# Scores and exponentials of two head groups in one step on TensorE, and PV in five parts

## The edit

A step of TensorE's program now issues one S chunk of group t and one E chunk of group t-2 together. The E chunk is of a head in the other half of the array; for that `p_at` now puts the head with the lowest bit flipped into a chunk of `PT`. From the fifth chunk on each chunk has two parts, and they alternate: S wide, E wide, S narrow, E narrow. PV, which was four blocks by key tile with three of them in a row, is now five parts: the first key tile is cut into columns 0 to 256 and 256 to 512, and one part stands after every two S and E chunks. At the start, the scores of the first group are issued one chunk at a time, and `q`, `k` and `v` of the last batch stand after chunks 5, 6 and 7.

```diff
--- before.py
+++ after.py
@@ -265,13 +265,14 @@
 
         def p_at(hh, kblk):
 
+            across = hh ^ 1
             if kblk == 0:
-                return hh * 512, 512
+                return across * 512, 512
             if kblk == 1:
-                return (4 + hh) * 512, 384
+                return (4 + across) * 512, 384
             if kblk == 3:
-                return (4 + hh) * 512 + 384, 128
-            return (8 + hh % 2) * 512 + hh // 2 * 256, 256
+                return (4 + across) * 512 + 384, 128
+            return (8 + across % 2) * 512 + hh // 2 * 256, 256
 
         def e_bank(j, c):
 
@@ -281,32 +282,27 @@
 
 
 
-        EVEN = "S0 E0 S1 E1 V0 M S2 E2 V1 V2 V3 S3 E3 S4 E4"
-        ODD = "S0 E0 Y S1 E1 V0 M S2 E2 V1 V2 V3 S3 E3 S4 E4"
-        LAST = "S0 E0 Y S1 E1 V0 M S2 E2 YT V1 V2 V3 S3 E3 PROJ S4 E4"
+        EVEN = "S0 S1 V0 S2 S3 V1 M S4 S5 V2 S6 S7 V3 S8 S9 V4"
+        ODD = "S0 S1 V0 Y S2 S3 V1 M S4 S5 V2 S6 S7 V3 S8 S9 V4"
+        LAST = "S0 S1 V0 Y S2 S3 V1 M S4 S5 YT V2 S6 S7 PROJ V3 S8 S9 V4"
         STEPS = [order.split() for order in (EVEN, ODD, EVEN, LAST)]
 
-        LATER = {"S": 0, "E": 2, "V": 3, "M": 1, "Y": 4, "YT": QUADS, "PROJ": QUADS}
+        V_PARTS = ((0, 0, 256), (0, 256, 512), (1, 128, 512), (2, 256, 512), (3, 384, 512))
+
+        LATER = {"S": 0, "V": 3, "M": 1, "Y": 4, "YT": QUADS, "PROJ": QUADS}
 
         def later(what):
             return LATER[what.rstrip("0123456789")]
 
 
         BANKS = 4
-
-        def chunks_of(what):
-
-            n = int(what[1:])
-            return 2 * n, 2 * n + 1
-
-        TURNS = [(j, turn) for j in range(QUADS) for what in STEPS[j] if what[0] not in "EV"
-                 for turn in ([f"S{c}" for c in chunks_of(what)] if what[0] == "S" else [what])]
+        TURNS = [(j, what) for j in range(QUADS) for what in STEPS[j] if what[0] != "V"]
         assert len(TURNS) % BANKS == 0
 
         def before_part(j, what):
 
             after = STEPS[j][STEPS[j].index(what):]
-            return min(chunks_of(w)[0] for w in after if w[0] == "S")
+            return min(int(w[1:]) for w in after if w[0] == "S")
 
 
         END = {(QUADS - 1, "M"): 0, (1, "Y"): 1, (QUADS - 1, "Y"): 0, (QUADS - 1, "YT"): 0}
@@ -842,48 +838,40 @@
                 w = (i + 1) * P
                 return pe.matmul(dst, rows_of(qb, hh, j, ROWS)[:, i * P:w], rows_of(kb, hh, j, ROWS)[:, 0:w])
 
-            def s_pair(b, j, n):
-
-                t = 4 * b + j
-                if n == 0:
-                    pe.wait_ge(qk_in[j], 64 * (b + 1))
-                c, _ = chunks_of(f"S{n}")
-                if n < 2:
-                    for g in range(2):
-                        s_tile(take_bank(b, j, f"S{c + g}"), c + g, j, 3).then_inc(s_done, 1)
-                    return
-                wide, hh = (384, c - 4) if n < 4 else (256, 0)
-                banks = []
-                for g in range(2):
-                    banks.append(take_bank(b, j, f"S{c + g}"))
-                    s_tile(banks[g][:, 0:wide], hh + g, j, wide // P - 1)
-                for g in range(2):
-                    s_tile(banks[g][:, wide:512], hh + g + (0 if n < 4 else 2), j, 512 // wide - 1 if n == 4 else 0
-                           ).then_inc(s_done, 1)
-
-            def e_pair(b, j, n):
-
-                t = 4 * b + j
-                if n == 0:
-                    pe.wait_ge(m_in[j], 32 * (b + 1))
-
-                def part(c, hh, kblk):
-                    off, w = p_at(hh, kblk)
-                    off -= c * 512
-                    return pe.matmul(e_bank(j, c)[:, off:off + w], rows_of(kb, hh, j, ROWS + 3)[:, kblk * P:(kblk + 1) * P],
-                                     rows_of(qb, hh, j, ROWS + 3)[:, kblk * P:])
-
-                pieces = ((0,), (0,), (1, 3), (1, 3), (2, 2))[n]
-                for m, kblk in enumerate(pieces):
-                    for g in range(2):
-                        c = 2 * n + g
-                        if m == 0:
-
-                            need(pe, exp_done, E_CHUNKS * t + c - (1 if j % 2 == 0 and c < 2 else 2))
-                        hh = (c % 4) if n < 4 else g + 2 * m
-                        last = part(c, hh, kblk)
-                        if m == len(pieces) - 1:
-                            last.then_inc(e_done, 1)
+            def scores(s_at, e_at, c):
+
+                wide = 512 if c < 4 else 384 if c < 8 else 256
+                if s_at:
+                    b, j = s_at
+                    if c == 0:
+                        pe.wait_ge(qk_in[j], 64 * (b + 1))
+                    bank = take_bank(b, j, f"S{c}")
+                    last = s_tile(bank[:, 0:wide], c % 4 if c < 8 else c - 8, j, wide // P - 1)
+                    if c < 4:
+                        last.then_inc(s_done, 1)
+                if e_at:
+                    b2, j2 = e_at
+                    t = 4 * b2 + j2
+                    if c == 0:
+                        pe.wait_ge(m_in[j2], 32 * (b2 + 1))
+
+                    need(pe, exp_done, E_CHUNKS * t + c - (1 if j2 % 2 == 0 and c < 2 else 2))
+
+                    def e_part(hh, kblk):
+                        off, w = p_at(hh, kblk)
+                        off -= c * 512
+                        return pe.matmul(e_bank(j2, c)[:, off:off + w],
+                                         rows_of(kb, hh, j2, ROWS + 3)[:, kblk * P:(kblk + 1) * P],
+                                         rows_of(qb, hh, j2, ROWS + 3)[:, kblk * P:])
+
+                    across = c % 4 ^ 1 if c < 8 else c - 8 ^ 1
+                    last = e_part(across, c // 4)
+                    if c < 4:
+                        last.then_inc(e_done, 1)
+                if s_at and c >= 4:
+                    s_tile(bank[:, wide:512], c % 4 if c < 8 else c - 6, s_at[1], 0 if c < 8 else 1).then_inc(s_done, 1)
+                if e_at and c >= 4:
+                    e_part(across if c < 8 else across + 2, 3 if c < 8 else 2).then_inc(e_done, 1)
 
             def max_transposes(b, j):
                 t = 4 * b + j
@@ -894,18 +882,20 @@
                                         nmax_p[:, i, :, :, :].rearrange("p g m s -> p (g m s)"), ident_b[:, :])
                 last.then_inc(mT_done, 1)
 
-            def pv(b, j, kblk):
+            def pv(b, j, n):
 
                 t = 4 * b + j
-                if kblk == 0:
+                kblk, lo, hi = V_PARTS[n]
+                if n == 0:
                     pe.wait_ge(vst_ok, t + 1)
                     if j % 2 == 0:
                         need(pe, y_evac, pair(b, j))
                 pe.wait_ge(p_masked, 4 * t + (1, 2, 4, 4)[kblk])
                 for hh in range(4):
                     off, w = p_at(hh, kblk)
-                    last = pe.matmul(y_ps[32 * hh:32 * hh + 32, kblk * P:], v_st[:, j % 2, kblk, hh, :],
-                                     PT[:, j % 2, off:off + w], start=(kblk == 0 and j % 2 == 0),
+                    off -= kblk * P
+                    last = pe.matmul(y_ps[32 * hh:32 * hh + 32, lo:hi], v_st[:, j % 2, kblk, hh, :],
+                                     PT[:, j % 2, off + lo:off + hi], start=(n == 0 and j % 2 == 0),
                                      stop=(kblk == NT - 1 and j % 2 == 1))
                 if kblk == NT - 1:
                     last.then_inc(pv_done, 1)
@@ -932,19 +922,23 @@
                     last = pe.matmul(bank[:, i * P:(i + 1) * P], yT[:, i * P:(i + 1) * P], wproj[:, :])
                 last.then_inc(proj_done, 1)
 
-            PARTS = {"S": s_pair, "E": e_pair, "V": pv, "M": max_transposes, "Y": y_transposes,
+            PARTS = {"V": pv, "M": max_transposes, "Y": y_transposes,
                      "YT": proj_transposes, "PROJ": proj}
 
             def attention(b, steps=range(QUADS)):
                 for j in steps:
                     for what in STEPS[j]:
                         at, part = back(b, j, later(what)), what.rstrip("0123456789")
+                        if part == "S":
+                            if at or back(b, j, 2):
+                                scores(at, back(b, j, 2), int(what[1:]))
+                            continue
                         if at is None:
                             continue
                         if part in ("YT", "PROJ"):
                             PARTS[part](at[0])
                         else:
-                            PARTS[part](*at, *([int(what[1:])] if part in "SEV" else []))
+                            PARTS[part](*at, *([int(what[1:])] if part == "V" else []))
 
             for s in range(B - 1):
                 up(0, s)
@@ -965,22 +959,23 @@
...
-            s_pair(0, 0, 0)
+            scores((0, 0), None, 0)
+            scores((0, 0), None, 1)
...
-            s_pair(0, 0, 2)
+            scores((0, 0), None, 4)
             transposes(1, B - 1)
-            q(B - 1)
-            s_pair(0, 0, 3)
-            k(B - 1)
-            v(B - 1)
-            s_pair(0, 0, 4)
+            for c in range(5, S_CHUNKS):
```

(20 more changed lines are left out.)

## The program it belongs to

```python
qkv = x @ w_attn + b_attn
q, k, v = jnp.split(qkv, 3, axis=-1)
...
q, k, v = (heads(q), heads(k), heads(v))
scale = 1.0 / np.sqrt(hd).astype(np.float32)
attn = jnp.einsum('bhqd,bhkd->bhqk', q, k) * scale
causal = jnp.tril(jnp.ones((Tt, Tt), dtype=bool))
attn = jnp.where(causal, attn, -jnp.inf)
attn = jax.nn.softmax(attn, axis=-1)
y = jnp.einsum('bhqk,bhkd->bhqd', attn, v)
y = y.transpose(0, 2, 1, 3).reshape(Bb, Tt, C)
return y @ w_proj + b_proj
```

## The kernel as it stood

| | |
|---|---|
| median of 3 runs | 257.76 us (256.06 to 261.01) |
| the profiled execution | 255.93 us, span 254.2 us |
| TensorE matmuls busy | 215.1 us (85%) |
| VectorE busy | 203.7 us (80%) |
| ScalarE busy | 143.4 us (56%) |
| GpSimd busy | 106.7 us (42%) |
| chain that ended last, by engine | TensorE 59%, VectorE 18%, issue 10%, GpSimd 5% |

### One profiled run, no edit

One profiled execution on the slowest core, in us unless ns is written; L12 is line 12 of the kernel. 1 busy time (PEld: TensorE's weight loads), 2 busy tenths in 40 slices (PEclk: granted clock), 3 DMA queues, 4 the chain that ended last, 5 costly groups with the idle time before them and its releaser, 6 DMA issues.

```text
span 254.2 us, 5703 instructions
## 1 busy us (share of the span) xinstructions
PE 215.1 (85%) x1602; PEld 111.3 (44%) x1602; DVE 203.7 (80%) x779; ACT 143.4 (56%) x255; POOL 106.7 (42%) x204
## 2 busy tenths in 40 slices
PE   0799995968588988888988898898889788999994
PEld 0666864644213332332523333433333333459664
DVE  5799999898999699789588989898897876737811
ACT  2174461614457587576566767676775668680540
POOL 3452481917355574355053344235333464903000
PEclk9999999999955698897779979997997979999999
DMA  6624002658332025024012022012100005200411
GB/s 202 188 99 165 3 0 78 221 175 286 113 126 62 6 63 178 16 84 159 10 62 64 2 64 63 7 59 62 52 14 0 6 3 168 85 0 3 165 41 41
DMA packets 21054, 20.31 MB, mean 80 GB/s; under 512 B 2086, under 2 KB 19884, under 8 KB 21036
## 3 DMA queue, kind: packets, MB, share of 16 engines
q1 hardware_dynamic: 20208, 19.57, 24.5%
q10 hardware_dynamic: 828, 0.53, 0.7%
HBM read 12.52 MB, written 7.37 MB: 78 GB/s over the span
## 4 chain that ended last, share of the span: by engine, by line
PE 59%; DVE 18%; issue 10%; POOL 5%; ACT 3%; DMA 2%; DVEq 0%; SPq 0%; POOLq 0%; ACTq 0%
PE PS L907 18%; DVE PS L1135 11%; PE PS L843 9%; PE PS L797 8%; PE PS L779 8%; PE PS L873 6%; DVE nmax L1135 5%; ACT PT L689 2%; DMA x_sb<-in_L_attn_x 2%; PE PS L767 2%; PE PS L932 2%; PE PS L893 2%; POOL rstd L502 1%; POOL x_sb L507 1%; POOL x_sb L511 1%
## 5 line engine op out<-in xcount | busy, mean ns | idle before, releaser
L1135 DVE CUSTOM_DVE_ANT_0 PS<-PS,causal 128x512 f32<-128x512 f32 (+3 forms) x256 | 116.9, 526 | 20.0 <-PE PS L843 19.9
L689 ACT ACTIVATE PT<-PS 128x512 f32<-128x512 f32 x160 | 85.5, 602 | 34.7 <-PE PS L873 34.0
L577 POOL TENSOR_SCALAR_AFFINE_SELECT PT<-PT 128x512 f32<-128x512 f32 x64 | 40.1, 642 | 71.3 <-ACT PT L689 71.2
L843 PE MATMUL PS<-kb,qb 48*128 48x512 bf16 (+3 forms) x256 | 49.7, 335 | 15.4 <-DVE nmax L1135 13.3
L873 PE MATMUL PS<-qb,kb 51*128 51x512 bf16 (+3 forms) x256 | 48.2, 332 | 6.9 <-ACT PT L689 6.6
L907 PE MATMUL PS<-PT,v_st 128*32 128x128 f32 (+3 forms) x512 | 49.1, 504 | 0.0
L1135 DVE DVE_READ_ACCUMULATOR2_ANT nmax<- 128x1 f32 x256 | 36.4, 142 | 0.0
L843 PEld LDWEIGHTS PS<-kb,qb 48*128 48x128 bf16 x256 | 12.9, 96 | 42.8 <-DVE nmax L1135 33.0
L797 PEld LDWEIGHTS PS<-w2e,hT 128*128 128x128 f32 x256 | 29.9, 192 | 2.6 <-issue 1.9
L797 PE MATMUL PS<-w2e,hT 128*128 128x128 f32 x256 | 30.6, 275 | 0.0
L779 PE MATMUL PS<-xT,w1e 128*128 128x512 f32 x64 | 29.3, 601 | 0.0
(11 more groups left out here) (82 smaller groups left out, 205.7 us busy)
## 6 DMA issues: line engine op xcount, KB each, us to landing
even_bc<-even_rows SPq DMA_DIRECT2D x8, 512.0 KB, 3.6
qb<-q_rows SPq DMA_DIRECT2D x32, 96.0 KB, 2.3
kb<-k_rows SPq DMA_DIRECT2D x32, 96.0 KB, 2.4
q_rows<-qp SPq DMA_DIRECT2D x4, 384.0 KB, 2.8
k_rows<-kp SPq DMA_DIRECT2D x4, 384.0 KB, 2.9
x_sb<-in_L_attn_x SPq DMA_DIRECT2D x4, 256.0 KB, 5.6
q_rows<-qp SPq DMA_DIRECT2D x4, 256.0 KB, 3.1
k_rows<-kp SPq DMA_DIRECT2D x4, 256.0 KB, 3.2
```

The lines of the kernel that those rows point to most:

```text
L577: pool.affine_select(out=part, in_=part, compare_op=ALU.is_ge, fill=0.0, base=0, pattern=[[0, 4], [1, P]], channel_multiplier=-1).then_inc ...
L689: act.activation(PT[:, j % 2, c * 512:(c + 1) * 512], e_bank(j, c), ACT.Exp).then_inc(exp_done, 1)
L843: return pe.matmul(dst, rows_of(qb, hh, j, ROWS)[:, i * P:w], rows_of(kb, hh, j, ROWS)[:, 0:w])
L1135: return dve.tensor_tensor_reduce(out=src, in0=src, in1=causal[:, T - src.shape[1]:T], scale=-1.0, scalar=-NEG, op0=ALU.add, op1=ALU.min, ...
```

## A guess before measuring

It took VectorE's maxima to fill most of a group's time, its idle time being what can be won: 257.8 us, less 10.2 of score waits, plus 3.5 for switches and stalls, gives 251 us, from 243 to 259.

## On the chip

New time over old: 0.9152, so faster.

| | before | after |
|---|---|---|
| median | 258.29 us (256.06 to 261.01) | 235.77 us (234.79 to 236.52) |
| ratio after to before | | 0.9152 (95%: 0.9076 to 0.9229) |
| span of the profiled execution | 254.2 us | 233.1 us |
| VectorE busy | 203.7 us | 203.1 us |
| TensorE matmuls busy | 215.1 us | 204.6 us |

The kernel became 8.5% faster. Now and then a run lies over 1.5% above the fastest of its kernel; the medians include such runs, the ratios leave them out. VectorE works as long as before; it waits less: its idle time, span less busy time, fell from 254.2 - 203.7 = 50.5 us to 233.1 - 203.1 = 30.0 us. These 20.5 us are nearly the whole difference of the spans, 21.1 us.

The account below looks back on a forecast made before the run.

Parts of the forecast that it names:

- VectorE's waits for score matmuls are what can be won: Attention: VectorE's maxima take most of a group's time; of its idle time, 18.8 us in 120 are waits for score matmuls.
- PV blocks ahead of the scores make them: TensorE in attention: PV pieces of 1.43 to 1.72 us and 1.00 us hold scores back; four score banks don't always cover them.
- the longest hold: The last three PV blocks run as one piece of 1.43 to 1.72 us; after the cut, pieces last 0.7 to 0.9 us.
- TensorE works in order: TensorE in attention: matmuls run in program order, so scores wait behind PV pieces of up to 1.72 us.
- about half of the 18.8 us goes: VectorE's score waits in attention: half expected to go with shorter PV pieces, 10.2 us over all attention.
- the factor 130/120: Scales the saved VectorE score waits from 120 us to the 130 us of all attention, giving 10.2 us.
- 3.5 us come back: TensorE, 16 groups: three more score/PV switches each and late exponential chunks ending side-by-side runs, 0.2 us a group.
- The other side: TensorE's score/exponential pairing half lost: 0.17 us in ten chunks of 16 groups, 27 us, some 15 exposed; 263 us; slower 0.16.

## Looking back

### Why the time fell three times as far as predicted

The main cause: TensorE held the score chunks back behind runs of PV that stood ahead of them in its program, and VectorE, whose row maxima take most of a group's time, ran its ring of four score banks dry. Spread in five parts between the score chunks, PV no longer does that. With that half of the change alone the kernel took 236.93 us (ratio 0.9292), and VectorE's waits for scores in attention fell from 18.8 to 2.4 us; with the other half alone, one bank of scores beside one of exponentials and PV in its old places, it took 249.99 us (0.9794) and 15.1 us of waits stayed. The whole change has 0.9152.

The prediction, step by step:

- That VectorE's waits for score matmuls are what can be won, and that PV blocks ahead of the scores make them: right. All of them lay behind PV, 10.3 of the 18.8 us behind the run of three blocks, which the prediction took as the longest hold, and 8.5 us behind the first block and the transposes, there only in groups whose first block ran below full clock. The direction followed from it. That TensorE works in order held for scores behind PV, though not for matmuls in opposite halves of the array (below).
- That about half of the 18.8 us goes, 10.2 us for all of attention: this is the step that failed. The half was worked out from no row, and the factor 130/120 on it adds waits that aren't there: from 75 to 205 us they are 18.8 us too. In the kernel after, 2.4 us of score waits are left, in the whole span 3.5 of 19.9 us. The step took the blocks' lengths as fixed (1.43 to 1.72 us for the three, 1.00 for the first), where a 0.77 in the granted clock of one stretch and a 0.50 in another were in the table of busy times that it read. The first block took 1.06 us at full clock and up to 1.94 at half, and the groups with the slow block had 2.2 us of waits each against 0.56. The gaps ahead of PV came from the same order: TensorE fills the ring, waits, then runs PV. The change removed both, the hold and the half clock under it: its granted clock is 1.00 from 91 us on.
- That the clock matters by itself is shown, not only read: with the old order and four filler matmuls a group, which held the granted clock at 1.00 from 91 us on, the kernel took 248.17 us (0.9765) although TensorE had more to do. And with PV cut to 40% of its columns, in the old order, the clock fell to 0.72, the last three blocks took 1.51 us all the same in 10 of 14 groups, and the kernel took 248.18 us instead of the 235 to 241 us expected of shorter work.
- That 3.5 us come back (the 0.2 us a group that it took make 3.2 us for 16), from more switches between scores and PV and from exponentials that stall the scores: not seen. TensorE's busy time fell from 215.1 to 204.6 us, and the waits of E matmuls for ScalarE from 5.0 to 2.7 us. Single terms of this cost may exist under the gain; the runs give no size to them. Together with the 10.2 us this made a forecast gain of 6.8 us; measured are 22.5 us, of which, by the profiles, 16.4 us are waits for scores and 2.6 us waits for `rstd`, on which the prediction had no term.
- The other side, 263 us by half of the pairing lost: the time is far from it. In the kernel after, S and E matmuls of opposite halves start within 0.01 us of each other at the chunk where neither waits:

```profile
156.68 0.28 PE L839 MATMUL PS<-kb,qb 48*128 48x256 bf16 x1
156.69 0.28 PE L863 MATMUL PS<-qb,kb 51*128 51x256 bf16 x1
```

Elsewhere they start up to 0.21 us apart (151.07 and 151.28 us). What a lost pairing would cost isn't shown. With S and E of the same half put beside each other the kernel took 238.30 us (0.9360), 1 to 2% more than the change, but two S and then two E matmuls of opposite halves ran side by side there instead. The Trainium skill ("TensorE: Matmul & The Clock Gate", Part 3, on packing small matmuls) says that matmuls in different row groups of the array run at the same time, while matmuls start and end in program order; the two starts above agree with the first. With the second the trace of the same-half kernel disagrees: its program has S, E, S, E, and both S matmuls start at 155.69 us, ahead of both E matmuls at 155.91 us.

Open: which of the two cuts, that of the first key tile or the parting of the three blocks in a row, carries how much; this wasn't tried. Why one bank each without the new PV places still gives 2.1% is only argued: with one E chunk instead of two in the way, an S chunk waits for less. And what lets the clock fall is known only in part: waits of 0.38 and 0.26 us stood ahead of a PV block at half clock (175.00 us) and of one at full clock (139.90 us). Of the fillings, the first, with repeated E matmuls, left S matmuls 11.1 of their 13.3 us of waits for VectorE and didn't hold the clock; the second, ahead of the S matmuls, left 1.7 us and did. They also differ in rows and operands, so the gaps are the likely reason and not the shown one.

### What to carry to other kernels

Where one engine with a fixed order of work feeds another through a small ring, count the longest stretch for which it does something else, and cut that into pieces with a feed between each, before anything is made faster. Read such a stretch at the clock that it really gets: look at the granted clock in windows as short as a step of the program, and at the same block at both levels; where a burst leaves gaps ahead of itself, evening the work out can give back the clock as well as the wait. Making the burst's work smaller in its old place may only lower the clock under it.

### What the hardware showed that was not expected

- TensorE's granted clock fell to half in a kernel whose TensorE is busy 85% of the time, with waits of at most 0.94 us between matmuls from 75 to 205 us (0.38 and 0.26 us ahead of the fall at 175 us). The Trainium skill ("TensorE: Matmul & The Clock Gate", Part 1) has it that the default is throttled and activity releases it; the rise from 0.85 to 0.95 over 75 to 205 us with four fillers ahead of the S matmuls of each group, in the same order of work, agrees. Repeated E matmuls, also more activity, left it at 0.86.
- Less work on TensorE can leave its time as it was: three PV blocks of 384, 256 and 128 columns took 1.50 us at full clock, and three of 128 columns took 1.51 us at half clock and 0.86 us at full clock.
- Four filler matmuls a group, 64 in all with 23.8 us of busy time, made the kernel 2.3% faster; TensorE was busy for 219.0 us in place of 215.1.
- Matmuls in opposite halves of the array can start out of the program's order: of S, E, S, E, with the first two in one half and the last two in the other, both S matmuls started 0.22 us ahead of both E matmuls.
